# FP4 weight chunks quantized in pairs, and another emission order in the causal attention loop

### What does this kernel compute?

```python
# layer 0
xn = layernorm(x)
s  = channel_attention(xn, w_q, w_k, w_v, w_o)        # 64x64 softmax per head
h  = silu(fp4_linear(xn, w_gate)) * fp4_linear(xn, w_up)
g  = silu(fp4_linear(h, w_down))
x  = x + s * g
# layer 1
xn = layernorm(x)
s  = causal_attention(xn, Wq, Wk, Wv, Wo)             # 16 heads of 64, 2048 keys
g  = silu(xn @ sign(weight).T)
x  = x + s * g

def fp4_quant_dequant(x):       # for activations and for the three FP4 weights
    xb = x.reshape(..., -1, 16)
    scale = max(max(abs(xb)) / 6, 1e-12)
    return nearest_grid(xb / scale) * scale   # grid 0 .5 1 1.5 2 3 4 6, with sign
```

### What does the change do?

Three things. A side job of w_gate and w_up now loads two chunks, quantizes them together by `fp4_quant_multi` (each step for both chunks before the next step) and stores both; there are 11 such jobs instead of 22, and still one side job ahead of each tile. w_down, whose rows are 2816 wide, keeps one chunk to a job. In the attention loop the output matmul of segment `idx - 2` is emitted ahead of the score matmul of segment `idx` (before: that of segment `idx - 1` after the exponential of `idx`), and the two buffers for probabilities alternate by segment instead of by key block. `Op` gets two fields that nothing reads.

```diff
 def prep_fp4_weight(ctx, src_name, dst_name, nrows, pools):
...
-    def mk_chunk(c):
+    def mk_pair(c0):
         def emit():
-            b = c % 2
-            dma(P, "sync", wt[b], io[src_name][128 * c:128 * (c + 1), 0:ncol],
-                tag=f"{src_name}.ld{c}")
-            for hf in range(nh):
-                t = dict(tmp[b % ntmp])
-                t["w"] = wt[b].sub(0, 128, hw * hf, hw * (hf + 1))
-                fp4_quant(P, ob[b].sub(0, 128, hw * hf, hw * (hf + 1)),
-                          wt[b].sub(0, 128, hw * hf, hw * (hf + 1)), t,
-                          tag=f"{src_name}.q{c}.{hf}")
-            dma(P, "gpsimd", sc[dst_name][128 * c:128 * (c + 1), 0:ncol], ob[b],
-                tag=f"{src_name}.st{c}")
+            cs = [c for c in (c0, c0 + 1) if c < nr]
+            jobs = []
+            for c in cs:
+                b = c % 2
+                dma(P, "sync", wt[b], io[src_name][128 * c:128 * (c + 1), 0:ncol],
+                    tag=f"{src_name}.ld{c}")
+                for hf in range(nh):
+                    t = dict(tmp[b % ntmp])
+                    t["w"] = wt[b].sub(0, 128, hw * hf, hw * (hf + 1))
+                    jobs.append((ob[b].sub(0, 128, hw * hf, hw * (hf + 1)),
+                                 wt[b].sub(0, 128, hw * hf, hw * (hf + 1)), t))
+            if ntmp >= len(jobs):
+                fp4_quant_multi(P, jobs, tag=f"{src_name}.q{c0}")
...
+            for c in cs:
+                b = c % 2
+                dma(P, "gpsimd", sc[dst_name][128 * c:128 * (c + 1), 0:ncol], ob[b],
+                    tag=f"{src_name}.st{c}")
         return emit
 
-    for c in range(nr):
-        ctx["side"].append(mk_chunk(c))
+    step = 2 if nh == 1 else 1
+    if step == 2:
+        for c0 in range(0, nr, 2):
+            ctx["side"].append(mk_pair(c0))
...
     def stage_jloop(bloc, n):
...
-        for idx in range(nseg + 1):
+        LAGS = 2
+        for idx in range(nseg + LAGS):
+            if LAGS <= idx < nseg + LAGS:
+                jb, q4, ci, nw = segs[idx - LAGS]
+                PT = PTd[(idx - LAGS) % 2]
+                opv = pb[4 + q4][0:65, (ci % 512):(ci % 512) + nw]
+                mm(P, opv, View(vt.buf, 0, 128, vt.c0 + 65 * jb, vt.c0 + 65 * (jb + 1)),
+                   PT.sub(0, 128, ci, ci + nw),
...
             if idx < nseg:
                 jb, q4, ci, nw = segs[idx]
                 i0 = 128 * jb
-                PT = PTd[jb % 2]
+                PT = PTd[idx % 2]
                 spv = pb[2 + idx % 2][0:128, 0:nw]
...
-                       ALU.mult, tag=f"p3.D{bloc}.{n}.{jb}")
-            if idx >= 1:
-                jb, q4, ci, nw = segs[idx - 1]
-                PT = PTd[jb % 2]
-                opv = pb[4 + q4][0:65, (ci % 512):(ci % 512) + nw]
-                mm(P, opv, View(vt.buf, 0, 128, vt.c0 + 65 * jb, vt.c0 + 65 * (jb + 1)),
...
+                       ALU.mult, eng="vector", tag=f"p3.D{bloc}.{n}.{jb}")
```

More of the change, by code:

```diff
@@ L96 @@
     __slots__ = ("idx", "engine", "fn", "is_dma", "tag", "inc_needed",
-                 "inc_count", "wait_edges", "narrow")
+                 "inc_count", "wait_edges", "narrow", "minspan", "has_psum")
     def __init__(self, idx, engine, fn, is_dma, tag):
@@ L129, in op @@
         o = Op(len(self.ops), engine, fn, is_dma, tag)
+        allv = list(reads) + list(writes)
+        o.has_psum = any(v.buf.space == "psum" for v in allv)
+        o.minspan = min((v.c1 - v.c0 for v in allv), default=0)
         if is_dma:
-            spans = [v.r1 - v.r0 for v in list(reads) + list(writes)
-                     if v.buf.space == "sbuf"]
+            spans = [v.r1 - v.r0 for v in allv if v.buf.space == "sbuf"]
             o.narrow = bool(spans) and min(spans) < 128
@@ new lines, in emit, with mk_one @@
+            if ntmp >= len(jobs):
+                fp4_quant_multi(P, jobs, tag=f"{src_name}.q{c0}")
+            else:
+                for ji, job in enumerate(jobs):
+                    fp4_quant_multi(P, [job], tag=f"{src_name}.q{c0}.{ji}")
+            for c in cs:
+                b = c % 2
+                dma(P, "gpsimd", sc[dst_name][128 * c:128 * (c + 1), 0:ncol], ob[b],
+                    tag=f"{src_name}.st{c}")
+        return emit
+    step = 2 if nh == 1 else 1
+    if step == 2:
+        for c0 in range(0, nr, 2):
+            ctx["side"].append(mk_pair(c0))
+    else:
+        def mk_one(c):
+            def emit():
+                b = c % 2
+                dma(P, "sync", wt[b], io[src_name][128 * c:128 * (c + 1), 0:ncol],
+                    tag=f"{src_name}.ld{c}")
+                for hf in range(nh):
+                    t = dict(tmp[0])
+                    t["w"] = wt[b].sub(0, 128, hw * hf, hw * (hf + 1))
+                    fp4_quant_multi(
+                        P, [(ob[b].sub(0, 128, hw * hf, hw * (hf + 1)),
+                             wt[b].sub(0, 128, hw * hf, hw * (hf + 1)), t)],
+                        tag=f"{src_name}.q{c}.{hf}")
+                dma(P, "gpsimd", sc[dst_name][128 * c:128 * (c + 1), 0:ncol], ob[b],
+                    tag=f"{src_name}.st{c}")
+            return emit
+        for c in range(nr):
+            ctx["side"].append(mk_one(c))
@@ L1124, in stage_jloop @@
         nseg = len(segs)
-        for idx in range(nseg + 1):
+        LAGS = 2
[6 more added lines that the diff above has]
+                   PT.sub(0, 128, ci, ci + nw),
+                   start=(jb == 0), stop=(jb == min(4 * q4 + 3, NT_B - 1)),
+                   tag=f"p3.O{bloc}.{n}.{jb}.{ci}")
             if idx < nseg:
@@ L1138, in stage_jloop @@
                        PT.sub(0, 128, i0, i0 + 128), sb["tri01"].full,
-                       ALU.mult, tag=f"p3.D{bloc}.{n}.{jb}")
-            if idx >= 1:
-                jb, q4, ci, nw = segs[idx - 1]
-                PT = PTd[jb % 2]
-                opv = pb[4 + q4][0:65, (ci % 512):(ci % 512) + nw]
-                mm(P, opv, View(vt.buf, 0, 128, vt.c0 + 65 * jb, vt.c0 + 65 * (jb + 1)),
-                   PT.sub(0, 128, ci, ci + nw),
-                   start=(jb == 0), stop=(jb == min(4 * q4 + 3, NT_B - 1)),
-                   tag=f"p3.O{bloc}.{n}.{jb}.{ci}")
+                       ALU.mult, eng="vector", tag=f"p3.D{bloc}.{n}.{jb}")
     def stage_norm_evac(bloc, n):
```

### What did one profiled run look like?

How to read it: one execution, slowest core, us unless ns; L and a number is a source line. 1 busy time by engine, 2 the same in 40 slices (tenths; PEclk the granted TensorE clock), 3 DMA queues, 4 the chain that set the end, 5 groups by cost and what they waited for, 6 DMA issues and landing times.

```text
span 9971.8 us, 77387 instructions; the slowest of 8 cores (9903.8 to 9971.8 us)
## 1 busy us (share of the span) xinstructions
PE 4647.2 (47%) x17654; PEld 1678.3 (17%) x17838; DVE 4042.2 (41%) x5097; ACT 2284.7 (23%) x3335; POOL 1802.1 (18%) x908
## 2 busy tenths in 40 slices
PE   0222224577422222222555545575666565566666
PEld 0111112332111011000111135431011011011011
DVE  4556525636664555556100155312222324322223
ACT  2222223333321122122000000012333331333332
POOL 2212203314443444444000001110000000000000
PEclk7556556677656555565666667785555556555556
DMA  4111114343213111111222233331000004000004
GB/s 111 47 50 52 40 42 120 94 120 132 104 67 87 48 46 43 48 46 51 78 79 77 89 100 85 95 96 42 14 12 9 14 9 127 12 14 11 9 14 120
DMA packets 680256, 612.05 MB, mean 61 GB/s; under 512 B 577532, under 2 KB 578172, under 8 KB 670598
## 3 DMA queue, kind: packets, MB, share of 16 engines
q1 hardware_dynamic: 622662, 369.29, 14.3%
q0 software_dynamic: 57152, 237.80, 6.7%
HBM read 269.87 MB, written 237.76 MB: 51 GB/s over the span
## 4 chain that ended last, share of the span: by engine, by line
PE 29%; DVE 24%; issue 17%; SPq 10%; ACT 8%; DMA 6%; POOL 4%; DVEq 1%; ACTq 0%; POOLq 0%
PE pb L352 29%; SPq L276 10%; ACT fpool L317 5%; DVE fpool L290 5%; POOL fpool L301 4%; DVE fpool L331 4%; DVE fpool L301 3%; DVE fpool L341 3%; DVE fpool L373 3%; DVE bpool L373 2%; ACT apool L317 2%; DVE fpool L289 1%; DMA out<-fpool 1%; DMA qf<-bpool 1%; DVE apool L301 1%
## 5 line engine op out<-in xcount | busy, mean ns | idle before, releaser
L352 PE MATMUL pb<-wpool,bpool 128*128 128x512 bf16 (+1 forms) x6868 | 2099.5, 461 | 2444.6 <-DVE fpool L301 1243.9
L317 ACT ACTIVATE fpool<-fpool 128x1408 f32<-128x1408 f32 (+7 forms) x913 | 1076.9, 1223 | 3586.1 <-DVE fpool L373 2051.0
L301 POOL TENSOR_TENSOR fpool<-fpool 128x1408 f32<-128x1408 f32 (+2 forms) x420 | 1479.3, 3534 | 1717.1 <-DVE fpool L289 1686.1
L352 PEld LDWEIGHTS pb<-wpool,bpool 128*128 128x128 bf16 x7040 | 786.5, 113 | 3730.5 <-issue 3499.2
L352 PE MATMUL pb<-apool 128*65 128x512 bf16 (+7 forms) x2560 | 1090.8, 558 | 357.8 <-DVE apool L301 282.4
L290 DVE TENSOR_SCALAR fpool<-fpool 128x1408 f32<-128x1408 f32 (+7 forms) x1108 | 976.6, 909 | 202.7 <-ACT fpool L317 163.6
L317 ACT ACTIVATE apool<-pb 128x512 bf16<-128x512 f32 (+3 forms) x1280 | 670.1, 533 | 649.9 <-PE pb L352 640.1
L373 DVE TENSOR_TENSOR bpool<-fpool 128x1024 bf16<-128x1024 f32 (+2 forms) x204 | 386.6, 1907 | 1021.7 <-POOL fpool L301 981.5
L352 PE MATMUL pb<-bpool,wpool 128*128 128x128 bf16 x6144 | 511.6, 255 | 616.1 <-DVE bpool L289 247.0
L341 DVE COPY fpool<-pb 1x512 f32<-1x512 f32 (+1 forms) x512 | 341.3, 680 | 953.1 <-PE pb L352 952.1
L352 PE MATMUL pb<-fpool,ones_col 64*1 64x512 f32 x512 | 476.6, 1032 | 501.5 <-DVE fpool L301 320.5
(11 more groups left out here) (67 smaller groups left out, 1922.9 us busy)
## 6 DMA issues: line engine op xcount, KB each, us to landing
gate_s<-fpool POOLq DMA_DIRECT2D x32, 1408.0 KB, 6.7
fpool<-gate_s SPq DMA_DIRECT2D x32, 1408.0 KB, 5.9
hq<-bpool POOLq DMA_DIRECT2D x32, 704.0 KB, 3.4
fpool<-x_in SPq DMA_DIRECT2D x16, 1024.0 KB, 5.3
xn_tm<-fpool POOLq DMA_DIRECT2D x16, 1024.0 KB, 4.7
xn_bf<-bpool POOLq DMA_DIRECT2D x32, 512.0 KB, 4.0
bpool<-xn_bf SPq DMA_TRANSPOSE x1024, 2.3
fpool<-xn_tm SPq DMA_DIRECT2D x32, 512.0 KB, 4.0
```

Source lines behind the costliest of these rows:

```text
L301: return e.tensor_tensor(dap, aap, bap, _op)
L317: return e.activation(_d.ap, _s.ap, _f, **kw)
L352: return e.matmul(_o.ap, _l.ap, _r.ap, start=_st, stop=_sp)
```

### What were the times without the change?

| What | Value |
|---|---|
| time, median of 2 runs | 9945.71 us (9929.55 to 9961.87) |
| time of the profiled execution | 9973.32 us |
| its span, slowest core | 9971.8 us |
| spans of the 8 cores | 9903.8 to 9971.8 us |
| busy in the span: PE (TensorE matmul) | 4647.2 us, 47% |
| busy: DVE (VectorE) | 4042.2 us, 41% |
| busy: ACT (ScalarE) | 2284.7 us, 23% |
| busy: POOL (GpSimd) | 1802.1 us, 18% |
| shares of the chain that ended last | PE 29%, DVE 24%, issue 17%, SP queue 10%, ACT 8% |

### What was expected?

Each chunk was taken as bound by its own quantization chain, hiding its tile. Shorter chunks against 11 uncovered tiles per stage gave +22 us in the first stage and +61 in the second, about +83: 10025 us, range 9960 to 10095.

### Did it help?

The edit cost 1.2% of the run time.

The changed kernel takes 10065.67 us (median, 10051.41 to 10082.62) beside 9942.33 us of the kernel before: ratio 1.0123, 95% interval 1.0107 to 1.0138, so 123 us slower. The time lies in the predicted range and on the predicted side, 40 us above the predicted 10025.

A forecast was written before the change was run, and what follows sets the result against it.

The forecast's parts named there:

- the attention loop changes nothing: Second attention: score and output matmuls reach each engine in the old order, and alternating buffers add no uncovered wait; nothing moves.
- the price of the bare tiles: 11 tiles per stage lose their cover: 11 x 12.8 = 141 us in the first stage, 143 us beside gate tiles.
- the gain of the pairs: Paired chunks share one chain: w_up chunks go from 418 to 336 us, w_gate chunks from 482 to 363 us.
- the strongest rival: Uncovered tiles get a lower granted clock, 20 instead of 13 us each: 154 us more, 10180 us; slower by over 2%: 0.05.
- the estimate of a pair: GpSimd starts 14 us in, needs 15, last VectorE product 1.2: about 30.5 us beside gate tiles, 33 in the first stage.

### Why was the prediction right, and why it came out 40 us low?

**The main cause.** Pairing makes the quantization shorter, but the change also emits each pair ahead of a single tile, and so 11 tiles in each of two stages no longer run under the side work. That costs more than pairing gains. The runs show it outright: the same pairs, spread so that two tiles lie beside each, took 9863.2 us, 91 us less than the kernel before (9954.4), while pairs with one tile each took 10076.5 us, 122 us more than before. With single chunks, put two by two ahead of one tile, the kernel took 10222.9 us: the lost cover alone costs 269 us where nothing is gained for it.

**Right: the attention loop changes nothing.** The prediction argued that score and output matmuls reach TensorE in the order they had, because emitting the output matmul one step later and ahead of the next score matmul is the same order, and that the mask was on VectorE already. With this part alone the kernel took 9953.6 us beside 9954.4, ratio 1.0003 (0.9993 to 1.0013), with the same instructions in the same order on each engine.

**Right: the price of the bare tiles.** Predicted were 11 x 12.8 = 141 us in the first stage and 11 x 13 = 143 us in the gate stage. Measured on core 0 of both profiles: 262.4 instead of 115.7 us behind the last w_gate chunk (+146.7), and 156.9 instead of 19.9 us behind the last w_down chunk (+137.0). That is within 6 us in each stage. That the sum, 283.7, meets 284 is luck: the two misses cancel, and over the eight cores the sum runs from 267 to 285 us, with a mean of 276.

**Mis-sized: the gain of the pairs.** The sum had the 22 w_up chunks of the gate stage go from 418 to 336 us and the 22 w_gate chunks of the first stage from 482 to 363, a gain of 201 us; that was too large. The same core gained 155.7 us: from first to last store the w_gate chunks took 110.8 us and the w_up chunks 77.2 us less, while the first store of each came 14.9 and 10.3 us later, and w_down took 7.1 us more. That is 45 us of the sum; the stages behind, 5.5 us shorter on that core, gave a little back, which leaves the 40 us. (The sum of the prediction, 83 us over the 9945.7 then known, gives 10029; the forecast of 10025 is 4 lower.) A pair was estimated at 30.5 us beside gate tiles and 33 us in the first stage; it took about 32 and 34.4 us ((1913.2 - 1569.7)/10). Over 11 pairs in each stage that is some 32 of the 45 us. Another 6 are the step of the first stage before, 21.6 us on this core and not the 21.9 of the core it was read from, and 7 are the first w_down chunk, whose store came 56.2 instead of 49.6 us after the last w_up store; the sum put nothing down for that, and its cause is not known. The parts of the pair were off in both directions: GpSimd started 12.0 us into a pair, not 14, but its six passes took 17.8 us, not 15, since the first of them took 6.3 us and the others 2.3 each; and behind them VectorE needed 2.2 us, not 1.2, since the product of the first chunk, which was to run beside GpSimd's last pass, ended only 1.1 us behind it. (As estimated, the three parts add up to 30.2 and not 30.5 us.)

**Not borne out: the strongest rival.** It gave the uncovered tiles a lower granted clock and 20 us each, a price that no row gave. They took 262.4/21 = 12.5 us in the first stage, at a mean granted clock of 0.75 of full speed, and 156.9/13 = 12.1 us in the gate stage, at 0.80. On the same core before, the ten bare tiles of the first stage had 0.95 and took 11.6 us, so a lower clock went with about 1 us more a tile there and not 7. In the gate stage it went with nothing: cores 2 to 7 after had 0.89 to 0.91 and took 12.3 to 12.9 us a tile.

**What the two stages teach about cover.** In the gate stage the step is set by the quantization chain alone: 32.1 us per pair, with one tile of matmuls beside it or with two. In the kernel before, 19.0 us per chunk held 12 us of matmuls. A tile of matmuls is free while this chain runs, and costs its full 12 us behind it. In the first stage, where a tile also needs VectorE, a second tile beside a pair costs 3.8 us (38.1 instead of 34.4 us per pair), and 12.5 us behind the side work.

### What carries over to other kernels?

When background work is spread over the steps of a main loop, and the loop's own work fits under it as it did here, a faster unit of background work gains in full only if the loop's work still lies beside it: halving the number of side jobs must not halve the number of steps that they cover. Ahead of such a change, count the steps that will run bare, and price each by the rows of the steps that already do; here that price came out within 6 us of 141 and of 143. And before rating a new emission order in a loop, write down what each engine's own queue receives: here the new order left every queue as it was, and the time as well (9953.6 beside 9954.4 us).

### What did the runs show of the hardware?

GpSimd and VectorE held each other up in the paired form, which the estimate of a pair had left out. Groups of GpSimd instructions in the w_up stretch, core 0 (mean ns behind the busy time), after:

```profile
L303 POOL TENSOR_TENSOR fpool<-fpool 128x1024 f32<-128x1024 f32 x60 | 177.8, 2989 | 101.3 <-DVE fpool L291 101.3
```

and before:

```profile
L301 POOL TENSOR_TENSOR fpool<-fpool 128x1024 f32<-128x1024 f32 x63 | 154.1, 2446 | 177.3 <-DVE fpool L289 172.6 <-ACT fpool L317 1.6 <-POOL fpool L301 0.4
```

The mean of a GpSimd pass went from 2.45 to 2.99 us. It is the first of the six passes of a pair that grew; the timeline of one pair in the gate stage, after (start us, us, engine, line, instruction), has it beside VectorE's last scalar passes, and then the first of the two products:

```profile
2372.36 6.26 POOL L303 TENSOR_TENSOR fpool<-fpool 128x1024 f32<-128x1024 f32 x1 [10.17 <-DVE fpool L291]
2372.73 2.49 DVE L292 TENSOR_SCALAR fpool<-fpool 128x1024 f32<-128x1024 f32 x4
...
2375.14 1.29 DVE L291 TENSOR_SCALAR fpool<-fpool 128x1024 f32<-128x1024 f32 x2
...
2387.95 3.28 DVE L375 TENSOR_TENSOR bpool<-fpool 128x1024 bf16<-128x1024 f32 x1 [11.53 <-POOL fpool L303]
```

The first pass ends at 2378.62, 2.2 us after VectorE's last scalar pass (2376.43). That is about the length of each of the other five passes, 2.3 us, as if the first had begun only behind a run of six scalar passes. All ten pairs of the stretch have the same 17.8 us for the six passes. VectorE's groups of the same two stretches show who paid in turn, after:

```profile
L292 DVE TENSOR_SCALAR fpool<-fpool 128x1024 f32<-128x1024 f32 x120 | 74.9, 688 | 5.8 <-ACT fpool L319 5.1
L375 DVE TENSOR_TENSOR bpool<-fpool 128x1024 bf16<-128x1024 f32 x21 | 45.1, 2183 | 115.5 <-POOL fpool L303 115.5
```

and before:

```profile
L290 DVE TENSOR_SCALAR fpool<-fpool 128x1024 f32<-128x1024 f32 x126 | 126.3, 1016 | 34.3 <-ACT fpool L317 27.2 <-DVE fpool L290 0.5
...
L373 DVE TENSOR_TENSOR bpool<-fpool 128x1024 bf16<-128x1024 f32 x21 | 25.7, 1225 | 108.4 <-POOL fpool L301 108.4
```

With single chunks VectorE's scalar passes lost time (1016 against 688 ns) and GpSimd's first pass little (2.65 us); in pairs GpSimd's first pass became longer, and VectorE's last product of the first chunk, which runs against GpSimd's last pass for the second, took 3.28 us and pulled its group's mean from 1225 to 2183 ns. The Trainium skill, SBUF — State Buffer, "Who interferes with whom", says that of a VectorE instruction with two SBUF inputs, or in a 2-port mode, and a GpSimd instruction that reads SBUF, the one issued second waits for the whole of the first. The traces agree in that either engine can be the one that becomes longer, and go further in one point: the length of GpSimd's first pass fits a wait for a whole run of VectorE instructions, and not for one. No run here took the overlap away, so the mechanism is not shown by an experiment. Its size is: in each pair GpSimd's first pass lasts 3.9 us longer than the others, and the two products together 1.9 us longer than before, while the scalar passes got 0.33 us shorter each. How much of that lies on the path of a pair is not shown.
